# A linear-attention recurrence computed in chunks of 8 tokens instead of one scan per state row

### What does this kernel compute?

```python
w = jnp.exp(-jnp.exp(time_decay + jnp.tanh(xw @ decay_w1) @ decay_w2)).reshape(B, L, H, S)
r = (xr @ Wr.T).reshape(B, L, H, S)
k = (xk @ Wk.T).reshape(B, L, H, S)
v = (xv @ Wv.T).reshape(B, L, H, S)
g = jax.nn.silu(xg @ Wg.T)

def step(s, inp):
    k_l, v_l, w_l, r_l = inp
    a = k_l[..., :, None] * v_l[..., None, :]
    out = jnp.einsum('bhs,bhst->bht', r_l, faaaa * a + s)
    s_new = a + w_l[..., None] * s
    return (s_new, out)

_, outs = jax.lax.scan(step, s0, seq)
gm = jnp.mean(y, axis=-1, keepdims=True)
gv = jnp.mean((y - gm) ** 2, axis=-1, keepdims=True)
y = ((y - gm) * jax.lax.rsqrt(gv + EPS)).reshape(B, L, C) * gn_w + gn_b
x = x + y * g @ Wo.T
```

### Which lines change?

- Within a chunk of 8 tokens, y is made from pairs of tokens at distance d = 0 to 7: GpSimd multiplies receptance by decayed key, TensorE sums over the head's channels ("coef"), VectorE multiplies by the value, and TensorE adds the product into y's bank through the identity ("near").
- Keys and values are turned to tokens on partitions, and TensorE makes one state increment for each chunk ("outer").
- VectorE scans over chunk borders only: two scans of 512 elements for each group, then copies that lay the 64 states out as 32x32 blocks.
- TensorE reads each of the 64 states by four matmuls of 32 rows, 32 columns and 8 moving tokens ("read").
- Tokens are stored with a chunk's tokens NCH = 32 columns apart, which the evictions of the projections do.
- The ring has five banks. All four decays and the gates' mixing are made ahead of the first group.

```diff
+CH = 8
+HALF = L // 2
+NCH = HALF // CH
...
+NRING, RING0 = 5, 3
+GROUP_STEPS = 8
+MEAN, CENTRE, VAR, RSTD, GATE_W, TURN_R, SPREAD_R, GATE_Y = range(GROUP_STEPS)
...
+DIST_TILES = ((0,), (4,), (3, 5), (2, 6), (1, 7))
+NDT = len(DIST_TILES)
...
+def dist_len(d):
+    return (CH - d) * 2 * NCH
...
+def projections(item, g):
+    return [("bonus", item, g), ("gemm", item, W_K, g), ("gemm", item, W_R, g), ("dist", item, g, 0), ("dist", item, g, 1)]
+
+
+def near_units(item, g):
+    return [("coef", item, g, 0), ("dist", item, g, 2), ("values", item, g), ("dist", item, g, 3), ("dist", item, g, 4)]
+
+
+def far_units(item, g):
+    return [("coef", item, g, 1), ("near", item, g, 0), ("dist", item, g, 5), ("coef", item, g, 2), ("near", item, g, 1),
+            ("dist", item, g, 6), ("coef", item, g, 3), ("near", item, g, 2), ("dist", item, g, 7), ("coef", item, g, 4),
+            ("near", item, g, 3), ("dist", item, g, 8), ("prefix", item, g), ("keys", item, g), ("near", item, g, 4), ("steps", item, g)]
...
+            + mix_units(item, DECAY) + mix_units(item, KEY) + [("rank", item)] + mix_units(item, RECEPT)
+            + [("decay", item, 0)] + projections(item, 0) + mix_units(item, VALUE) + [("decay", item, 1), ("gemm", item, W_V, 0)]
+            + near_units(item, 0) + gates + [("decay", item, 2), ("decay", item, 3)] + far_units(item, 0))
...
+def after_mean(item, g):
+
+    norm = [("group", item, g, step) for step in (CENTRE, VAR, RSTD, TURN_R, GATE_W, SPREAD_R, GATE_Y)]
+    gate = [("gemm", item, W_G, g)]
+    if g == LAST:
+        return norm[:1] + gate + norm[1:]
+    near, far = near_units(item, g + 1), far_units(item, g + 1)
+    return (near[:3] + norm[:1] + near[3:] + gate + norm[1:3] + far[:2] + norm[3:4] + far[2:5] + norm[4:5] + far[5:8] + norm[5:6]
+            + far[8:11] + norm[6:] + far[11:])
...
-    events, groups, beside = [("spread", item * NREC // 2)], [], beside_units(item)
-    n, ended = 0, 0
...
+    events = []
+    for g in range(CT):
+        events += [("outer", item, g)]
+        if g < LAST:
+            events += projections(item, g + 1)
+        events += [("scan", item, g, 0), ("blocks", item, g, 0), ("read", item, g, 0)]
+        if g < LAST:
+            events += [("gemm", item, W_V, g + 1)]
+        events += [("scan", item, g, 1), ("blocks", item, g, 1), ("read", item, g, 1), ("group", item, g, MEAN)]
+        events += after_mean(item, g)
...
+        blocks = sx.rearrange("p c (a o j) -> p (c a) o j", o=2, j=RS)
...
-            def spread(pair):
-                item, g, j = pair // 32, pair // 8 % CT, pair % 8 * 2
-                if pair >= 2:
-                    pe_.wait_ge(sem["state_ready"], counts("state_ready", 2 * (pair - 2) + 1))
-                if j == 0:
-                    pe_.wait_ge(sem["high_ready"], counts("high_ready", item, g))
-                    pe_.wait_ge(sem["low_ready"], counts("low_ready", item, g))
-                for part in range(2):
-                    for jj in (j, j + 1):
-                        rows = slice(32 * (jj % 4), 32 * (jj % 4) + 32)
-                        mm = pe_.matmul(bank[pair % 2 * 2 + jj % 2], pick[rows, jj // 4, :],
-                                        value_parts[rows, g % 2, part, :], start=part == 0, stop=part == 1)
-                mm.then_inc(sem["spread_mm"], 1)
-
-            def read(a):
-                item, g, r = a // 16, a // 4 % CT, a % 4
-                if r == 0 and a:
-                    before = a - 1
-                    pe_.wait_ge(sem["y_summed"], counts("y_summed", before // 16, before // 4 % CT))
-                pe_.wait_ge(sem["rS_ready"], counts("rS_ready", 4 * a + 3))
-                for q in range(4):
-                    mm = pe_.matmul(bank[4][32 * q:32 * q + 32, :], places[:, 24 - 8 * r:56 - 8 * r],
-                                    S[:, (4 * a + q) % SLOTS, 0:L], start=r == 0, stop=r == 3)
+                return bank[RING0 + at % NRING]
+
...
+            def coef(e):
+                item, g, tile = e[1:]
+                ps = ring_bank(e)
+                pe_.wait_ge(sem["dist_ready"], counts("dist_ready", item, g, DIST_TILES[tile][-1]))
+                if tile == 0:
+                    pe_.wait_ge(sem["hu_ready"], counts("hu_ready", item, g))
+                wide = sum(dist_len(d) for d in DIST_TILES[tile])
+                pe_.matmul(ps[:, 0:wide], headall[:, :] if tile else hu[:, g % 2, :], pairs[:, tile, 0:wide],
+                           start=True, stop=True).then_inc(sem["ring_mm"], 1)
+
+            def near(e):
+                item, g, tile = e[1:]
+                pe_.wait_ge(sem["ring_dve"], counts("ring_dve", "coef", item, g, tile))
+                if tile == 0 and (item or g):
+                    before = item * CT + g - 1
+                    pe_.wait_ge(sem["y_taken"], counts("y_taken", before // CT, before % CT))
+                for d in DIST_TILES[tile]:
+                    mm = pe_.matmul(halves(bank[2])[:, :, d * NCH:], ident[:, :], near_columns(pairs[:, tile, :], d),
+                                    start=d == 0, stop=False)
+                mm.then_inc(sem["near_mm"], 1)
+
+            def to_tokens(e):
+                item, g = e[1:]
+                ps = ring_bank(e)
+                if e[0] == "keys":
+                    pe_.wait_ge(sem["dist_ready"], counts("dist_ready", item, g, CH))
+                else:
+                    pe_.wait_ge(sem["ring_act"], counts("ring_act", "gemm", item, W_V, g))
+                x = (key if e[0] == "keys" else value)[:, g, :].rearrange("p (a b) -> p b a", b=CT)
+                for b in range(CT):
+                    mm = pe_.transpose(ps[:, b * P:(b + 1) * P], x[:, b, :], ident[:, :])
+                mm.then_inc(sem["ring_mm"], 1)
+
+            def outer(e):
+                item, g = e[1:]
+                pe_.wait_ge(sem["ring_dve"], counts("ring_dve", "keys", item, g))
+                pe_.wait_ge(sem["ring_act"], counts("ring_act", "values", item, g))
+                if item or g:
+                    before = item * CT + g - 1
+                    pe_.wait_ge(sem["scanned"], counts("scanned", before // CT, before % CT, 1))
+                for b in range(CT):
+                    for o in range(2):
+                        for q in range(PAIRS):
+                            for r in range(2):
+                                rows, cols = slice(r * P // 2, (r + 1) * P // 2), slice(32 * q, 32 * q + 32)
+                                mm = pe_.matmul(bank[r].rearrange("p (j n b) -> p b n j", b=CT, j=RS)[cols, b, :, :], keysT[rows, b, o, cols],
+                                                values[rows, b, 2 * q + o, :, :].rearrange("p n j -> p (n j)"),
+                                                start=o == 0, stop=o == 1)
+                mm.then_inc(sem["outer_mm"], 1)
+
+            def read(e):
+                item, g, r = e[1:]
+                pe_.wait_ge(sem["blocks_ready"], counts("blocks_ready", item, g, r))
+                pe_.wait_ge(sem["prefix_ready"], counts("prefix_ready", item, g))
+                for n in range(NCH):
+                    for q in range(PAIRS):
+                        rows = slice(32 * q, 32 * q + 32)
+                        mm = pe_.matmul(halves(bank[2])[rows, r, n::NCH], blocks[rows, r * NCH + n, :, :].rearrange("p o j -> p (o j)"),
+                                        halves(recept[:, g, :])[rows, r, n::NCH], start=False, stop=r == 1 and n == NCH - 1)
                 mm.then_inc(sem["read_mm"], 1)
 
...
-            def recur(T):
-                item, g, j = T // NREC, T // RS % CT, T % RS
-                pair = T // 2
-                if T % 2 == 0:
-                    if j == 0:
...
-                    spread = psum[:, pair % 2 * 2 * BANK:(pair % 2 + 1) * 2 * BANK].rearrange("p (a l) -> p a l", a=2)
-                    dve_.tensor_tensor(
-                        spread, spread,
-                        key[:, g, :].unsqueeze(1).broadcast_to([P, 2, L]), ALU.mult).then_inc(sem["kv_ready"], 1)
...
-                if T >= SLOTS and T % 4 == 0:
...
-                dve_.tensor_tensor_scan(S[:, T % SLOTS, 1:L + 1], decay_[:, g % DECAYS, :], bank[pair % 2 * 2 + T % 2],
-                                        s0[:, g, j:j + 1], ALU.mult, ALU.add).then_inc(sem["state_ready"], 1)
+            def coef(e):
+                item, g, tile = e[1:]
...
+                ps = bank[RING0 + counts.tile[e] % NRING]
+                if tile == 0:
...
+                for d in DIST_TILES[tile]:
+                    weighed = dve_.tensor_tensor(near_columns(pairs[:, tile, :], d), near_columns(ps, d),
+                                                 halves(value[:, g, :])[:, :, 0:(CH - d) * NCH], ALU.mult)
+                weighed.then_inc(sem["ring_dve"], 1)
+
+            def prefix(e):
+                item, g = e[1:]
+                w = decay_[:, g, :]
...
+                base = 3 * counts("prefix_ready", item, g) - 3
```

(131 more changed lines are left out.)

297 lines of the change are left out of this document (116 added, 181 removed).

### What did one profiled run look like?

The page is one execution under the profiler, slowest core; times in us unless marked ns, Lnnn a source line. Parts: engine busy times, 40 slices in busy tenths (PEclk is TensorE's granted clock), DMA queues, the critical chain, the costliest instruction groups (busy, mean ns, idle before and its releaser), DMA issues. The chain is left out here.

```text
span 1082.4 us, 10142 instructions; the slowest of 8 cores (1058.8 to 1082.4 us)
## 1 busy us (share of the span) xinstructions
PE 898.3 (83%) x3488; PEld 436.4 (40%) x3488; DVE 607.7 (56%) x960; ACT 348.1 (32%) x733; POOL 295.5 (27%) x265
## 2 busy tenths in 40 slices
PE   5789899568798987899998798886697967667898
PEld 2455555233233332444433233332343524334487
DVE  2588887543888788240444878793402324445442
ACT  1498897021122221022121122210111115344442
POOL 0111000243656545021434664552211210000000
PEclk9899999879777765689998876765789887788999
DMA  6461000050000300032100000310111435311121
GB/s 204 94 182 26 2 1 2 6 189 1 0 1 1 126 32 36 1 114 78 50 28 0 1 1 5 112 39 1 39 39 59 135 128 169 131 66 66 65 78 40
DMA packets 19235, 63.49 MB, mean 59 GB/s; under 512 B 3216, under 2 KB 8080, under 8 KB 14480
## 3 DMA queue, kind: packets, MB, share of 16 engines
q1 hardware_dynamic: 18176, 58.90, 17.3%
q10 hardware_dynamic: 1008, 3.95, 1.2%
HBM read 55.11 MB, written 7.73 MB: 58 GB/s over the span
## 5 line engine op out<-in xcount | busy, mean ns | idle before, releaser
L881 PE MATMUL psum<-rw_xm,weights 128*128 128x512 f32 x320 | 179.3, 717 | 10.8 <-POOL rw_xm L1273 6.0
L1233 POOL TENSOR_TENSOR rw_S<-rw_S,rw_recept 128x512 f32<-128x512 f32 x128 | 149.1, 1178 | 123.6 <-DVE rw_S L960 106.7
L960 DVE TENSOR_TENSOR_SCAN rw_S<-rw_decay,rw_s,psum 128x512 f32<-128x512 f32 x128 | 158.4, 1269 | 2.3
L881 PEld LDWEIGHTS psum<-rw_xm,weights 128*128 128x128 f32 x320 | 72.1, 231 | 114.7 <-issue 112.0
L455 ACT ACTIVATE l_p<-l_nz,l_nmax 128x512 f32<-128x512 f32 x128 | 91.5, 718 | 28.7 <-DVE l_nmax L400 28.3
L954 DVE TENSOR_TENSOR psum<-psum,rw_key 128x1024 f32<-128x1024 f32 x64 | 77.7, 1215 | 28.7 <-PE psum L804 28.7
L273 PE MATMUL psum<-ident,l_p 128*128 128x128 f32 x512 | 81.3, 283 | 15.0 <-ACT l_pT L447 13.7
L400 DVE CUSTOM_DVE_ANT_0 l_nz<-psum,l_mask 128x512 f32<-128x512 f32 x128 | 82.8, 684 | 4.8 <-PE psum L282 4.2
L804 PE MATMUL psum<-rw_value_parts,pick 32*128 32x512 f32 x256 | 52.6, 531 | 37.8 <-DVE rw_S L960 37.7
L273 PEld LDWEIGHTS psum<-ident,l_p 128*128 128x128 f32 x512 | 60.7, 143 | 54.2 <-ACT l_pT L447 33.3
L1720 DVE CUSTOM_DVE_ANT_0 l_nz<-psum,l_mb 128x1024 f32<-128x1024 f32 x32 | 39.0, 1220 | 43.0 <-PE psum L1562 41.2
(11 more groups left out here) (211 smaller groups left out, 1328.6 us busy)
## 6 DMA issues: line engine op xcount, KB each, us to landing
weights<-in_rw_w SPq DMA_DIRECT2D x16, 1024.0 KB, 6.0
k_parts<-l_parts SPq DMA_DIRECT2D x8, 512.0 KB, 5.1
l_stack<-k_parts SPq DMA_DIRECT2D x16, 256.0 KB
l_m<-in_l_m SPq DMA_DIRECT2D x4, 1024.0 KB, 13.7
l_m<-in_l_m SPq DMA_DIRECT2D x8, 512.0 KB, 3.9
weights<-in_l_wk SPq DMA_DIRECT2D x2, 1024.0 KB, 6.3
weights<-in_l_wv SPq DMA_DIRECT2D x2, 1024.0 KB, 5.9
l_stack<-k_parts SPq DMA_DIRECT2D x16, 128.0 KB
```

Source lines behind the costliest of these rows:

```text
L881: mm = pe_.matmul(ps, weight[:, k, m * P:(m + 1) * P], x[:, k, :], start=k == 0, stop=k == CT - 1)
L960: dve_.tensor_tensor_scan(S[:, T % SLOTS, 1:L + 1], decay_[:, g % DECAYS, :], bank[pair % 2 * 2 + T % 2], s0[:, g, j:j + 1], ALU.mult, ALU ...
L1233: pool_.tensor_tensor(S[:, T % SLOTS, 0:L], S[:, T % SLOTS, 0:L], recept[:, g, :], ALU.mult).then_inc(sem["rS_ready"], 1)
```

### How long did it take before?

| what | us |
|---|---|
| median of three executions | 1075.12 (1074.0 to 1075.64) |
| the profiled execution, its span on the slowest core | 1082.4 |
| TensorE busy in it | 898.3 (83%) |
| VectorE busy in it | 607.7 (56%) |
| ScalarE busy in it | 348.1 (32%) |
| GpSimd busy in it | 295.5 (27%) |
| first and last start of a VectorE scan (L960) | 271.8 and 735.7 |

### Did it help?

The kernel now needs 10.5% more time.

The changed kernel takes 1186.91 us (median of five executions, 1183.9 to 1190.36), beside 1075.64 us for the kernel before in the same measurement. The ratio is 1.1045, with a 95% interval of 1.098 to 1.111: slower by a tenth. The profiled execution has a span of 1184.8 us on its slowest core, beside 1082.4 us before. In it cores 0 to 3 were the slower ones (median span 1179.2 us at a granted clock of 0.861, beside 1164.5 us at 0.877 for cores 4 to 7), so its spans are a little long.

The account below looks back on a forecast made before the run. VectorE and TensorE together were taken to hold the recurrence, TensorE alone after the change. Groups at 54 us instead of 40, less 4 for the clock, gave +80 us, plus fills of 10 us twice: 1170 us, between 1050 and 1270.

Parts of the forecast that it names:

- VectorE no longer counts, TensorE sets the pace: Recurrence: VectorE's 30 us a group give way to about 13 us, so TensorE sets the end.
- GpSimd's work is hidden: GpSimd in the recurrence: from 16 multiplications to about 8 full widths in 15 pieces, hidden.
- Reads 15 to 20 us a group: State reads on TensorE: 256 matmuls, 512 instruction pairs at an estimated 0.03 to 0.04 us, 15 to 20 us.
- the strongest way to a faster kernel: 32x32 reads run side by side: reads 6 us, outer products 3, group 38, about 1050 us; chance of faster 0.22.
- The norm at 4 us a group: Norm of each channel group: 4 us in the sum for a group.
- Outer products: State increments on TensorE: 64 outer products on parts of the array, about 6 us a group.
- Coef and near: Token-pair matmuls on TensorE: 4.5 widths each added, some 10 us a group.
- Turning keys and values: Turning keys and values on TensorE: 3 us added a group.
- projections 18: Projections on TensorE stay: eight instructions take 4.47 us, so four projections about 18 us a group.
- A group takes 54 us instead of 40: Recurrence, each channel group: about 54 us instead of 40; after the clock, +10 us for each of eight, +80 us.
- the fill 10 us twice: Fill ahead of each layer's first group: adds 10 us twice.
- A better clock gives back 4 us a group: TensorE's granted clock in the recurrence: slightly better, gives back 4 us a group.

### Why was the prediction right, and where its steps were not?

The forecast was 1170 us, between 1050 and 1270, most likely slower. The time is 1186.91 us. The sign and the range held, and so did the first half of the reason: TensorE sets the end once VectorE's scans are gone. The second half, that TensorE would have more work in each group, did not. In the first recurrence its busy time went from 144.9 to 140.8 us, and its time without work from 27.9 to 58.7 us. The split of the loss and two of its causes were not foreseen, so that the time came out within 17 us of the forecast is in good part luck.

**Main cause.** The changed kernel gives TensorE two stops in every channel group that the old one did not have: inside the reads, and ahead of the transpose that needs the reciprocal root. With both taken out together (half as many read matmuls for the same columns, and a multiplication in place of the power) the kernel ran at 0.994 of the kernel before, where the change alone is at 1.1045. The reads: 4096 MATMUL instructions and as many weight loads cost 46.3 us busy and 39.9 us of stops, and halving their number alone (two neighbouring chunks read with one state) took away 74 us. The power: 5.43 us on GpSimd for each group, for which TensorE waited 40.6 us; a multiplication in its place took away 53 us. The second part of the loss is the lead ahead of each layer's first group, 25.8 and 23.9 us longer; no run shortened it. In the run with both stops out the recurrence was 31 us a layer shorter than in the kernel before, and the leads 28 and 24 us longer.

**VectorE no longer counts, TensorE sets the pace: right in the main.** VectorE's work fell by 154 us, and TensorE is the busiest engine of the recurrence with 140.8 of 199.5 us. But its share fell from 84% to 71%, and it is a limit by order as well as by work: when coef and near were made in one pass, TensorE lost 53 us of work in them and the kernel only 4 to 6. Four waits of TensorE grew by 26 us together in that run, and the clock in the first recurrence was 0.70 instead of 0.78. "No longer counts" is a little strong too: TensorE still waited 14.7 us for VectorE's copy of the turned keys and 6.3 us for its state blocks, where it had waited 37.7 us for the scans.

**GpSimd's work is hidden: wrong for one instruction.** TensorE waited only 6.1 us for the pair products, but 40.6 us for the power.

**Reads 15 to 20 us a group, because pairs of a small matmul and its load come every 0.03 to 0.04 us: wrong in kind, and too large.** They run side by side: 256 MATMUL instructions and their loads took 2.3 us where nothing stopped them, 9 ns for a pair, while a single one lasted 180 ns. This is what the forecast had named as the strongest way to a faster kernel, with 6 us for a group; the busy time was 5.8 us (46.3 by 8). The Trainium skill, "TensorE: Matmul & The Clock Gate", section "Part 3: Packing small matmuls — row/col tiling", says that matmuls on different 32-row groups of the array overlap; the trace agrees, with those 9 ns. Beside this the reads have stops, with TensorE waiting for nothing that the profile shows: 5.0 us a group (39.9 by 8) that no term of the sum held. At the end of a layer each run of 128 MATMUL instructions and 128 loads, together the 256 of one packet on the instruction queue, began 3.6 us after the one before, and took 1.9 us. The likely cause is the supply of instructions; no run changed the supply alone. The Trainium skill, "Runtime: NRT & Kernel Launch", section "Instruction fetch mechanics", describes instructions coming in blocks of 16 KB, 256 of them, which agrees with the packets here (38 more of them for 9728 more instructions). It calls the cost of crossing into the next block mostly hidden, and here the measurement differs, if that inference holds: 39.9 us of TensorE time were not hidden.

**The norm at 4 us a group: the missed term.** The forecast priced the norm as before. Its matmuls stayed near that, but the reciprocal root moved to one GpSimd instruction of 5.43 us, with only one coef and one near (1.7 us) standing before the transpose that needs it in TensorE's order, and with GpSimd's next pair products queued after it. That is 5.1 us a group (40.6 by 8). The cost lies in the place as much as in the instruction: put alone into the old kernel, where recurrence steps stand beside it, the same power cost 10.8 us. The two figures have different bases, the root that it replaced there and a multiplication of 0.25 us here. By waits of TensorE it is 23.7 us there and 40.6 here.

**The other terms.** Outer products were forecast at 6 us a group and took 2.3 (18.1 by 8), side by side as the reads. Coef and near were forecast at 10 us and took 12.9 (103.5 by 8). Turning keys and values was forecast at 3 us and took 1.6 (12.6 by 8). The terms as the forecast lists them (projections 18, coef and near 10, turning 3, outer products 6, reads 15 to 20, norm 4) add up to 56 to 61 us, not to its 54. With its cheaper reads and outer products (6 and 3) they add up to 44, not 38, and by its own other terms (4 less for the clock, 20 us for the fills) that is about 1095 us and not 1050. Both of these cheap terms came true, and the kernel was slower all the same.

**A group takes 54 us instead of 40, the fill 10 us twice: the wrong split.** The recurrence of a layer takes 172.8 us before and 199.5 after, 43.2 and 49.9 us a group, so it lost 50 us over both layers where 80 were forecast. The leads lost another 50 (25.8 and 23.9) where 20 were forecast. The old 40 us left out the bare end of the last group. And the lead now holds, besides the gates' mixing and the decays that were moved there, the whole chain of coef and near of the first group. The two misses nearly cancelled, which is luck.

**A better clock gives back 4 us a group: right in direction, the size not shown.** The granted clock in the recurrence rose from 0.70 to 0.78, and the same 320 projection matmuls took 165.1 us instead of 179.3, 1.8 us a group. Both runs that shortened TensorE's stops raised it further (0.83 without the power, 0.85 with half the reads), and gained 15 to 16 us more than the stops and reads themselves; the run that shortened only matmuls lowered it to 0.70. The Trainium skill, "TensorE: Matmul & The Clock Gate", section "HAM oscillation — how this bites in real kernels", says that idle gaps between bursts of matmuls send the clock back to its lower level; these runs and the changed kernel agree in direction. The kernel before does not fit: TensorE was without work for only 27.9 of 172.8 us there, and its clock was 0.70 too. What set the clock in each is open.

**Left open.** The 11 us by which the two savings fall short of their sum were not taken apart; with both, the projections took 166.2 us, where they had taken 152.6 with half the reads alone, on another chip. The runs without the stops leave out the reciprocal root and the states of the odd chunks, so a whole kernel without them was not measured: the old square root with its four VectorE instructions was not tried in the chunk form, nor was another place for the power. How far the stops in the reads grow when weights are loaded at the same time was not tried either; four single stops of 3.7 to 6.1 us stood beside 1 MB loads, and the other twelve took 0.8 to 2.4 us.

### What carries over to other kernels?

Count the instructions of a burst as well as its columns: thousands of tiny matmuls can run side by side every 9 ns and then stand still after every 128 with their loads, here for 39.9 us in all. Half as many matmuls over the same columns took away 74 us, another order nothing. Ask of each small instruction that a change moves to another engine what the busiest engine has to do until it ends; eight powers of 5.4 us cost 53 us where at most 1.7 us of TensorE's work stood beside each, and 11 us more than the old root where recurrence steps did. Look at the lead ahead of a loop as well as at the loop: here it held half of the loss. And when an engine waits in several places, making its matmuls cheaper may give nothing (53 us of work gone, 4 to 6 us gained) while taking out the waits gave more than their length (38 us of wait, 53 us gained).

### What did the runs show of the hardware?

- The instruction queue brought packets of 16 KB, one for each 256 more instructions of TensorE, and in a long run of tiny matmuls one packet came each 3.6 us, with the DMA engines otherwise empty. That is 14 ns an instruction. TensorE issued the same 256 in 1.9 us, 7 ns each, at a granted clock of 0.55, and 512 of them in 2.3 us, 4.5 ns each, at a clock of 1.00.
- Stops of 3.7 to 6.1 us in the small matmuls stood beside 1 MB loads, the others took 0.8 to 2.4 us.
- A read of 32x32 weights with 16 moving columns took as long as one with 8: 128 MATMUL instructions of the one in 1.26 us, 256 of the other in 2.3 us.
- A power of 32 elements on each of 128 partitions took 5.43 us on GpSimd, and a multiplication of the same tiles 0.25 us.
